# Moving the turn of hs in front of the Y products

## What was changed

The turn of the next unit's hs moves from behind the hidden product of its own iteration to the place directly in front of the Y products of the iteration before, and goes to the upper half of bank 0, which the Y products don't write. It waits for Hdt of the current unit, which has then read that half. The last two units are turned into banks 3 and 4, one in front of and one behind the Y products of unit LATE. The wait for eT moves to the first Y products.

```diff
@@ -164,11 +164,11 @@
                                 for i in range(POW)]
         own_square = own_square[:, 0]
         trY = bank[:, 0:2, :]
-        tr = bank[:, 0, 0:TOK]
+        tr = bank[:, 0, TOK:2 * TOK]
         sqa = bank[:, 2, TOK:2 * TOK]
 
         LATE = NJ - LAG
-        tr_of = lambda u: tr if u < LATE else bank[:, 3 + (u - LATE) % 2, TOK * ((u - LATE) // 2):TOK * ((u - LATE) // 2) + TOK]
+        tr_of = lambda u: tr if u <= LATE else bank[:, 3 + (u - LATE - 1) % 2, 0:TOK]
         y_of = lambda u: bank[:, 5 if u >= LATE and (u - LATE) % 2 == 0 else 2, 0:TOK]
         ph = [bank[:, 3 + i, :] for i in range(2)]
         pg = bank[:, 5, 0:TOK]
@@ -1102,31 +1102,32 @@
                     hidden(k)
                 if k == 0:
                     decays()
-                if 0 <= u < LATE:
-                    pe.wait_ge(s["hs"], u + 1)
-                    if u == 0:
-                        pe.wait_ge(b["Gc"], 2)
-                        pe.wait_ge(g["eT"], 1)
-                    wait(pe, s["y1"], 2 * u)
-                    turn_hidden(u)
-                if u == LATE:
-
-                    for late in range(LATE, LATE + 2):
-                        pe.wait_ge(s["conv"], 3 * (late - LATE + NJ - 1))
-                        pe.wait_ge(s["hs"], late + 1)
-                        turn_hidden(late)
                 if k < NJ:
                     gate(k)
                 if k == 1:
                     cell_products()
                 if k == LAG - 1:
                     turn_input()
+                if 0 <= u + 1 <= LATE:
+                    pe.wait_ge(s["hs"], u + 2)
+                    if u + 1 == 0:
+                        pe.wait_ge(b["Gc"], 2)
+                    else:
+                        pe.wait_ge(s["Hdt"], u + 1)
+                        wait(pe, s["y1"], 2 * u)
+                    turn_hidden(u + 1)
+                if u == LATE:
+
+                    pe.wait_ge(s["conv"], 3 * (NJ - 1))
+                    pe.wait_ge(s["hs"], u + 2)
+                    turn_hidden(u + 1)
                 if 0 <= u < NJ:
                     pe.wait_ge(s["Hdt"], u + 1)
                     pe.wait_ge(s["M"], u + 1)
                     if u >= LATE:
                         pe.wait_ge(s["y1"], 2 * u)
                     if u == 0:
+                        pe.wait_ge(g["eT"], 1)
                         pe.wait_ge(n["hres"], CP)
                     for cp in range(CP):
                         for h in range(2):
@@ -1137,9 +1138,9 @@
                     mm.then_inc(s["Y"], 1)
                 if u == LATE:
 
-                    for late in range(LATE + 2, NJ):
-                        pe.wait_ge(s["hs"], late + 1)
-                        turn_hidden(late)
+                    pe.wait_ge(s["conv"], 3 * NJ)
+                    pe.wait_ge(s["hs"], NJ)
+                    turn_hidden(NJ - 1)
                 if 0 <= o < NJ:
                     if o == NJ - 1:
                         pe.wait_ge(c["ones"], 1)
```

## What the kernel has to compute

```python
proj = input_states @ W_in.T                      # gate, h_BC, dt
for i in range(K_):
    conv = conv + xpad[:, i:i + S, :] * conv_w[:, i]
h_BC = jax.nn.silu(conv)                          # hidden, Bm, Cm
...
D_resid = D[None, None, :, None] * Hs
Hdt = Hs * dt[..., None]
...
M = Gm * jnp.transpose(L_tri, (0, 2, 3, 4, 1))
Yd = jnp.einsum('bclsh,bcshp->bclhp', M, Hc)
...
y = (Yd + Yoff).reshape(B, S, NH, P_) + D_resid
yf = y.astype(jnp.float32) * jax.nn.silu(gate.astype(jnp.float32))
var = jnp.mean(yf * yf, axis=-1, keepdims=True)
yn = norm_w * (yf * jax.lax.rsqrt(var + EPS))
return yn @ W_out.T
```

## The kernel as it stood

| | before |
|---|---|
| time, median of 3 runs | 298.96 us (298.58 to 313.52) |
| time of the profiled execution | 298.52 us |
| its span on the slowest core (2) | 297.0 us |
| granted TensorE clock, by core | 0.992 to 0.997 |
| PE busy (matmul / weight load) | 89% / 80% |
| DVE, ACT, POOL busy | 72%, 56%, 60% |
| chain that ended last | DVE 36%, PE 34%, issue 17%, ACT 8% |

### One profiled run, no edit

The page is one execution under the profiler, slowest core; times in us unless marked ns, Lnnn a source line. Parts: engine busy times, 40 slices in busy tenths (PEclk is TensorE's granted clock), DMA queues, the critical chain, the costliest instruction groups (busy, mean ns, idle before and its releaser), DMA issues.

```text
span 297.0 us, 8483 instructions; the slowest of 8 cores (296.6 to 297.0 us)
## 1 busy us (share of the span) xinstructions
PE 263.6 (89%) x2477; PEld 239.0 (80%) x2477; DVE 212.6 (72%) x573; ACT 167.7 (56%) x363; POOL 178.7 (60%) x143
## 2 busy tenths in 40 slices
PE   0057899899999999999999999997979999999990
PEld 0057699889898989989899998885779899999980
DVE  4998976888898989889898988989763232233215
ACT  2161559857666675766667576667145455445331
POOL 0789586565747566574746656443433978888810
PEclk9999999999999999999999999999999999999996
DMA  6894035999678475395695445770205755300001
GB/s 126 195 330 159 4 108 151 273 341 175 201 162 194 149 212 181 114 233 156 195 189 168 159 130 193 200 214 15 96 14 168 221 184 179 104 1 2 1 0 72
DMA packets 10253, 44.33 MB, mean 149 GB/s; under 512 B 1760, under 2 KB 2656, under 8 KB 10208
## 3 DMA queue, kind: packets, MB, share of 16 engines
q1 hardware_dynamic: 10208, 43.79, 51.2%
HBM read 43.19 MB, written 0.59 MB: 147 GB/s over the span
## 4 chain that ended last, share of the span: by engine, by line
DVE 36%; PE 34%; issue 17%; ACT 8%; DVEq 2%; ACTq 0%; POOL 0%; POOLq 0%
PE bank L208 21%; DVE cv L717 9%; PE bank L1084 9%; DVE wolo L659 5%; DVE Z L725 5%; ACT cv L449 5%; DVE bank L774 3%; DVE bank L273 2%; DVE bank L792 2%; ACT sq L432 1%; PE bank L1030 1%; ACT L253 1%; PE bank L217 1%; DVE tok_T L272 1%; DVE tok_T L278 1%
## 5 line engine op out<-in xcount | busy, mean ns | idle before, releaser
L901 POOL TENSOR_TENSOR wlo<-stage,whi 128x1024 fp32r<-128x1024 f32 x49 | 122.7, 2506 | 15.4 <-DVE acc L839 7.6
L208 PE MATMUL bank<-hhi,whi 128*128 128x268 f32 (+1 forms) x260 | 76.7, 295 | 0.0
L208 PE MATMUL bank<-hhi,wlo 128*128 128x268 f32 (+1 forms) x260 | 74.1, 285 | 0.0
L208 PE MATMUL bank<-hlo,whi 128*128 128x268 f32 (+1 forms) x260 | 73.9, 284 | 0.0
L1084 PE MATMUL bank<-wohi,ys 128*128 128x512 f32 x192 | 71.1, 412 | 0.8 <-ACT ys L478 0.6
L948 POOL TENSOR_TENSOR M<-Z,G 128x256 f32<-128x256 f32 x32 | 23.6, 737 | 64.4 <-DVE Z L725 64.4
L717 DVE SCALAR_TENSOR_TENSOR cv<-bank,par,cv 128x256 f32<-128x256 f32 x96 | 46.4, 484 | 19.2 <-ACT cv L449 12.3
L346 ACT ACTIVATE whi<-stage 128x1024 fp32r<-128x1024 f32 x49 | 51.9, 1059 | 13.2 <-DMA stage<-in_w_mix 8.0
L208 PEld LDWEIGHTS bank<-hhi,whi 128*128 128x128 f32 x260 | 48.9, 188 | 1.5 <-issue 0.2
L208 PEld LDWEIGHTS bank<-hlo,whi 128*128 128x128 f32 x260 | 49.0, 189 | 1.1
L208 PEld LDWEIGHTS bank<-hhi,wlo 128*128 128x128 f32 x260 | 48.8, 188 | 0.0
(11 more groups left out here) (181 smaller groups left out, 502.1 us busy)
## 6 DMA issues: line engine op xcount, KB each, us to landing
stage<-in_w_mix SPq DMA_DIRECT2D x32, 768.0 KB, 5.3
stage<-in_w_ffn SPq DMA_DIRECT2D x16, 768.0 KB, 5.1
DEC<-decay SPq DMA_DIRECT2D x16, 256.0 KB, 6.5
stage<-in_w_bc SPq DMA_DIRECT2D x1, 512.0 KB, 6.1
out<-acc SPq DMA_DIRECT2D x2, 256.0 KB, 2.3
tok_x<-in_x SPq DMA_DIRECT2D x1, 136.0 KB, 2.6
par<-in_par SPq DMA_DIRECT2D x1, 128.0 KB, 6.5
w_dt<-in_w_dt SPq DMA_DIRECT2D x1, 128.0 KB, 8.2
```

The costliest lines, as they stand in the source:

```text
L208: mm = nc.tensor.matmul(outs, wx[i % WSLOTS][:, wcol], hx(k), start=(k == 0 and nth == 0), stop=(k == KE - 1 and nth == 2))
L901: tt(wlo[i % WSLOTS][:], stage[i % STAGES][:, 0:2 * E], whi[i % WSLOTS][:].bitcast(F32), ALU.subtract).then_inc(wt["lo"], 1)
```

## A guess before measuring

The prediction took the mixer loop to be paced by VectorE and ScalarE waiting on each other, not TensorE. From 298.96 us, 0 us per unit and about -0.2 us at the loop's ends gave 298.7 us, range 297.0 to 300.2 us.

## On the chip

Slower: a run takes 5.0% more time than it did.

The changed kernel took 313.71 us (median of 4 runs, 313.64 to 313.82). The kernel before, run beside it, showed 298.58, 298.96, 313.28 and 313.52 us. The ratio of the three runs in which all eight cores agreed (313.68 to 313.82 us) to the two shorter ones of the kernel before is 1.0501, with a 95% interval of 1.0471 to 1.0532: 5% slower. In three of the four runs all eight cores took 311.8 to 312.3 us at a mean granted clock of about 0.90; in the fourth, cores 0 to 3 took 312.0 to 312.1 us at 0.90, and cores 4 to 7, in the same run of the same program, 296.8 to 297.5 us at 0.995 to 0.997. The profiled execution of the kernel before has 296.6 to 297.0 us on its cores at 0.992 to 0.997.

A forecast was written before the change was run, and what follows sets the result against it.

The forecast's parts named there:

- the ring: Mixer loop: VectorE's Y, ScalarE's copy, square and weight split, first convolution tap, VectorE's taps, next Y; sets the pace without TensorE.
- about 1.2 us to spare: Mixer unit: the hidden product that the first tap reads starts at 150.23, the tap at 151.46.
- a unit gets 0 us: Mixer loop: moving the two turns (0.38 us) removes no work and adds 0 us per unit to the path setting the end.
- The turns mostly fill the wait of TensorE's weight load in front of Y: Before the Y products: the load already sat idle 0.26 us, M ending 0.11 us ahead; the turns (0.38 us) mostly fill that.
- If TensorE set the pace: Rival in the mixer loop: filling the 0.26 us saves about 8.3 us, giving 290.6 us; faster by over 2% had chance 0.04.
- The ends of the loop: First Hdt's 0.57 us wait shrinks, hidden product and first tap up to 0.38 us later: -0.57 to +0.38, say -0.2 us.
- The strongest way to slower: Y products 0.38 us later in 32 units, VectorE waiting throughout: +12.2 us, 311.1 us; slower by over 2% had chance 0.03.

## Review

### Why the prediction was right or wrong

The forecast was 298.7 us with a range of 297.0 to 300.2 us; the first measurement was 313.71 us, far outside.

**The main cause.** The 15 us are TensorE's granted clock, which stood at 0.81 from about 65 to about 224 us in the profiled execution; the other slow cores of the first measurement have the same mean over the span, 0.90. They are not time that the new order costs: four cores that kept the clock in one of those executions took 296.8 to 297.5 us, and when the changed kernel was run again, the executions with the clock kept took 298.58 to 299.12 us on two chips, 1.001 and 1.0005 times the kernel before (intervals 0.9997 to 1.0023 and 0.9996 to 1.0014). The kernel before, with two of its four times at 313.28 and 313.52 us beside the first measurement, had the slower time too, 0.1% under the changed kernel's; that its clock fell there as well is likely but not shown, as neither a clock nor a trace of those two is on record.

**How a lower clock becomes 15 us.** The mixer loop makes one unit of 128 channels per turn. At full clock a unit takes about 5.17 us, set by the ring in which VectorE and ScalarE wait for each other: from 59.07 to 198.75 us the kernel before did 27 units. TensorE needs little less: with two turns (transposes of hs) more per unit between hidden and gate products, of about 0.22 us (from the first turn to the second gate product, less one product's step), the kernel took 4.4 us more over 28 units, so only some 0.06 us of each 0.22 us fitted in. That is an estimate of TensorE's margin from those rows; the same two turns in front of the Y products cost 5.3 us, which leaves 0.03 us. At 0.81 its unit takes 5.75 us and ScalarE waits for it, 0.36 us in front of each first tap of the convolution, which reads TensorE's hidden product. From 59.32 to 213.47 us the changed kernel did the same 27 units, 14.5 us more than the kernel before; the difference of the spans is 312.2 - 297.0 = 15.2 us. The unit grew by 11%, less than the 23% by which a clock period at 0.81 is longer; the steps between products of 256 columns grew by 9%, from 0.122 to 0.133 us. What sets the rest of a step, no run here shows.

**Whether the order makes the fall likelier is open.** In the first measurement the cores of 7 of 8 dies (four runs, two dies of four cores each) went to 0.90 and 312 us with the changed kernel, and 2 of 4 executions of the kernel before took the same time. In three later measurements, each on a chip of its own, with 35 executions of the changed kernel and 45 of the kernel before, two cores had a mean of 0.82 or 0.83 in two of the changed kernel's and in none of the other's. The counts lean one way and are too small to settle it. What is shown is that the order does not bring the fall by itself: 33 of those 35 executions had none in the mixer, as far as the mean clock and the span of each core tell. The likeliest reason that the order could give, 24 long products of a unit on end, found no support either: with two turns more in front of Y and the long products still on end, no core fell in the mixer in 7 executions, and with the two turns between the long products none did in 6. All 13 ran on a chip on which the changed kernel itself fell there once in 12, so they rule out little.

**Step by step.**
- *TensorE is nowhere in the ring that sets the pace, with about 1.2 us to spare, so a unit gets 0 us.* This is the step that failed. In the measured executions the term of 0 us per unit was 5.75 - 5.17 = 0.58 us: at 0.81 TensorE sets the pace. At full clock the step held: VectorE still waits 0.41 us for the first tap, and 27 units take 139.6 us, as before (139.7 us). But the 1.2 us that the forecast read as TensorE's to spare was how early one product starts ahead of its reader (by its modelled end, 1.06 us), not how much longer TensorE may take per unit; that margin was some 0.06 us. The forecast treated TensorE as far from the limit, and took the clock of the one profiled execution, 0.992 to 0.997, as given, although one of the three times before stood at 313.52 us. With a near tie and a clock that may fall, the range should have reached 313.5 us.
- *The turns mostly fill the wait of TensorE's weight load in front of Y.* Right in part. In the kernel before the load for the Y products starts 0.11 to 0.13 us behind the end of M, its input from GpSimd, in every unit from 110 to 173 us, so there it most likely waited for M. In the changed kernel at full clock M is done at least 0.29 us ahead of the load: that wait is filled. But another idle time came in its place, 0.17 us behind the turn in nearly every unit; what it waits for, no run here shows. At full clock, where TensorE did not set the pace, it cost nothing.
- *If TensorE set the pace, filling its idle time would save 8.3 us.* At 0.81 TensorE did set the pace, and nothing was saved: the load in front of Y is idle for 0.21 us there, in 25 units.
- *The ends of the loop: -0.57 to +0.38 us, say -0.2 us.* The gain did not come and the loss did, in part: the first Hdt (the turned hs times dt) stopped waiting for its turn, yet the tap behind it waited 0.36 us for the later hidden product, and VectorE went on at 53.99 instead of 53.71 us. At the end of the program cores at full clock are 0.2 to 0.3 us later (medians 297.0 to 297.1 against 296.7 to 296.8 us). That lies in the stated bounds, but the forecast of -0.2 us had the sign wrong, by 0.4 to 0.5 us.
- *The strongest way to slower: Y 0.38 us later in each unit and VectorE waiting for all of it, 311.1 us.* The size is near the measured time by accident. At full clock the load for Y starts 0.18 us less ahead of VectorE's reading of Y than before (152.72 against 154.12 us, where it was 152.12 against 153.70 us), VectorE does not wait for it, and the time stays.

**The level and the spread of the fall.** The clock fell to 0.81 on all eight cores in the profiled execution. The Trainium skill, page "TensorE: Matmul & The Clock Gate", Part 1, describes a peak-current limiter that takes a whole die to 13/16 of the clock (81.2%) once three of its cores run dense matmuls, and advises to budget for it in sustained work on all cores. The level agrees with the 0.81 measured here; that current is what trips it, no run here shows. The rest agrees only in part: in 33 of 35 later executions of the changed kernel all eight cores kept their clock through the mixer, as far as their means tell, with TensorE busy for 137.4 of 139 us in one that was profiled, and with hs turned into the other half of the bank in the kernel before, two cores of a die had 0.82 in the feed-forward part while the other two had 0.97 and 0.99.

### What to carry to other kernels

Before a time of a kernel on eight cores is put down to a change, read the granted clock of every core: one core that kept its clock, in the same execution, separates the cost of the code from that of the clock. If the kernel before shows two times, as here 298.58 and 313.52 us, a forecast has two likely cases, and the second is priced by the engine that a lower clock makes the slowest. Slack ahead of a reader is not slack per turn of the loop; to size the latter, add a little work and see how much of it the time shows.

### What the runs showed of the hardware that was not expected

- A third level of the granted clock, 0.81, beside 1.00 and the 0.50 of the idle last microseconds, holds for most of a stage: about 159 us in the mixer in the first measurement, and most of the last 66 us in the feed-forward part in two later ones on two chips.
- It fell on all eight cores within about a microsecond in one execution, and on pairs of neighbours (0 and 1, 2 and 3, 4 and 5, or 6 and 7) in others.
- How often differs from one measurement, each on its own chip, to the next more than from kernel to kernel: some cores have a mean of about 0.95, which goes with a fall in the feed-forward part, in 22 of 22 executions of the two kernels on one chip, in 16 of 29 on another, and in none of 29 on a third.
